# Loading the tail-tile numbers in pairs instead of eight at a time

### Which function is being tuned?

```python
def agg(emb):                                   # called twice; 12500 x 64
    a_input = jnp.concatenate([emb[head], emb[tail]], axis=-1)
    h = a_input @ fc_w.T + fc_b
    e = jnp.sum(h * relation_emb[edge_type], axis=-1)
    e = jnp.where(e > 0, e, 0.2 * e)
    w = softmax of e over the edges of one head
    return segment_sum(emb[tail] * w[:, None], head) + emb
```

### Which lines change?

In the tail phases a load of two tile numbers stands in front of each pair of groups, and the load of eight at the head of the chunk is gone. The head phases go on loading eight at a time; their call only gets the arguments of the new form.

```diff
-            def load_tiles(table, c):
+            def load_tiles(table, grp, count=2):
                 return nc.values_load_multi_w_load_instructions(
-                    table[:, bass.ds(c * CH, CH)], engines=[mybir.EngineType.PE], min_val=0, max_val=NT - 1,
+                    table[:, bass.ds(grp, count)], engines=[mybir.EngineType.PE], min_val=0, max_val=NT - 1,
                     skip_runtime_bounds_check_because="at most the last tile when made")[1]
...
                         c = 2 * i + u
-                        tiles = load_tiles(tail_tile, c)
                         if p == 0:
                             pe.wait_ge(t_built, c + 1)
...
                         for n in range(CH):
                             grp = CH * c + n
+                            if n % 2 == 0:
+                                tiles = load_tiles(tail_tile, grp)
                             at_least(pe, t_evac, QG * p + grp - 7 if not is_int(c, 0) else 0)
...
-                                                   table[:, bass.ds(tiles[n] * (3 * width) + k * width, width)],
+                                                   table[:, bass.ds(tiles[n % 2] * (3 * width) + k * width, width)],
...
-                        tiles = load_tiles(head_tile, m)
+                        tiles = load_tiles(head_tile, m * CH, CH)
```

### Where does the old version spend its time?

The page is one execution under the profiler, slowest core; times in us unless marked ns, Lnnn a source line. Parts: engine busy times, 40 slices in busy tenths (PEclk is TensorE's granted clock), DMA queues, the critical chain, the costliest instruction groups (busy, mean ns, idle before and its releaser), DMA issues.

```text
span 17294.5 us, 484347 instructions
## 1 busy us (share of the span) xinstructions
PE 11326.0 (65%) x137166; PEld 9030.7 (52%) x137167; DVE 12557.5 (73%) x42970; ACT 9081.5 (53%) x30201; POOL 9166.5 (53%) x9997
## 2 busy tenths in 40 slices
PE   4976666766674552555555476777777676777775
PEld 3666666666664551333333476555555575555554
DVE  6777777777773113888888788777777787777777
ACT  0077777777773332555555234555555334555554
POOL 0077777777777776555555001555555002555554
PEclk9978887778876665555555698555555797555555
DMA  1000000000005993555555587444444586444444
GB/s 60 0 3 2 2 2 2 2 2 2 2 2 194 360 367 97 187 185 186 186 187 169 152 280 240 144 144 142 144 143 133 192 278 213 143 142 144 145 144 126
DMA packets 1087008, 2269.86 MB, mean 131 GB/s; under 512 B 281027, under 2 KB 683843, under 8 KB 961092
## 3 DMA queue, kind: packets, MB, share of 16 engines
q1 hardware_dynamic: 811716, 1842.86, 31.3%
q0 software_dynamic: 273536, 407.45, 9.5%
HBM read 1445.60 MB, written 804.09 MB: 130 GB/s over the span
## 4 chain that ended last, share of the span: by engine, by line
issue 24%; POOL 20%; PE 11%; DVE 3%; ACT 1%; DMA 1%; DVEq 0%; POOLq 0%; SPq 0%; ACTq 0%
POOL arena L718 13%; PE bank L1775 8%; POOL arena L708 7%; PE bank L1851 1%; PE bank L1817 1%; PE bank L1807 1%; DVE arena L1263 1%; DVE arena L1451 1%; ACT arena L811 1%; PE bank L1891 0%; DVEq L1454 0%; DVE arena L1392 0%; PE bank L1886 0%; DMA arena<-emb_rows 0%; POOLq L707 0%
## 5 line engine op out<-in xcount | busy, mean ns | idle before, releaser
L682 POOL DMA_INDIRECT sorted_records<-arena x3232 | 3483.9, 1078 | 1861.5 <-DVE arena L1153 997.3
L718 POOL DMA_INDIRECT arena<-tail_rows,idx_c x2904 | 2867.9, 988 | 2958.7 <-DVE idx_c L1295 2307.4
L1851 PE MATMUL bank<-arena 128*128 128x65 bf16 x34560 | 2383.6, 242 | 2086.7 <-POOL arena L708 1964.1
L1851 PEld LDWEIGHTS bank<-arena 128*128 128x128 bf16 x34560 | 1973.2, 129 | 3047.4 <-issue 1650.2
L708 POOL TENSOR_TENSOR arena<-arena 128x260 bf16<-128x260 f32 x2880 | 1806.3, 627 | 2864.9 <-DVE arena L1451 2823.1
L855 ACT ACTIVATE arena<-arena,expo 128x65 f32<-128x65 f32 x11520 | 3036.8, 335 | 11.7
L1392 DVE CUSTOM_DVE_ANT_0 arena<-bank,arena 128x512 bf16<-128x512 f32 x2880 | 1983.3, 689 | 1110.2 <-PE bank L1817 759.8
L772 ACT ACTIVATE arena<-arena 128x98 bf16<-128x98 bf16 x9696 | 2774.5, 374 | 0.0
L1775 PE MATMUL bank<-arena 128*128 x34560 | 1950.7, 224 | 969.6 <-issue 711.3
L1775 PEld LDWEIGHTS bank<-arena 128*128 128x128 bf16 x34560 | 1869.7, 109 | 1050.9 <-issue 1023.5
L1817 PE MATMUL bank<-lg_rows,pick 24*128 24x512 bf16 x2880 | 1713.2, 595 | 589.8 <-issue 578.5
(11 more groups left out here) (271 smaller groups left out, 18407.0 us busy)
## 6 DMA issues: line engine op xcount, KB each, us to landing
tail_rows<-arena SPq DMA_DIRECT2D x360, 1056.0 KB
arena<-tail_one_hots SPq DMA_DIRECT2D x240, 1024.0 KB, 4.9
arena<-head_one_hots SPq DMA_DIRECT2D x240, 1024.0 KB, 6.9
arena<-edge_one_hots SPq DMA_DIRECT2D x960, 256.0 KB, 3.0
arena<-tail_lo_rows SPq DMA_DIRECT2D x120, 1024.0 KB
tail_one_hots<-arena SPq DMA_DIRECT2D x120, 1024.0 KB
arena<-head_lo_rows SPq DMA_DIRECT2D x120, 1024.0 KB
head_one_hots<-arena SPq DMA_DIRECT2D x120, 1024.0 KB, 9.4
```

The lines of the kernel that those rows point to most:

```text
L682: g.indirect_dma_start(out=rec_d, out_offset=bass.IndirectOffsetOnAxis(ap=dest8[k][:, s:s + 1], axis=0), in_=rec8[k][:, 4 * s:4 * s + 4], ...
L718: g.indirect_dma_start(out=gin[u * CH + n], out_offset=None, in_=rows_d, in_offset=bass.IndirectOffsetOnAxis(ap=idx_c[u % 2][:, n:n + 1], ...
L1851: ins = t.matmul(banks[5 + n % 2][:, 0:W0], edge_oh[n // 2][:, (n % 2 * R + r) * P:(n % 2 * R + r + 1) * P], cut, start=r == 0 and k == 0, ...
```

### How long did it take before?

| | |
|---|---|
| time, median of 3 (lowest to highest) | 17259.41 us (17254.58 to 17263.07) |
| the profiled execution, its time | 17296.21 us |
| its span | 17294.5 us |
| TensorE matmul busy | 11326.0 us (65%) |
| VectorE busy | 12557.5 us (73%) |
| ScalarE busy | 9081.5 us (53%) |
| GpSimd busy | 9166.5 us (53%) |
| tail phase 0, about 5424 to 6630 us | DMA share 0.92, granted TensorE clock 0.67 |
| tail phase 1, about 9757 to 10673 us | DMA share 0.84, granted clock 0.95 |
| tail phase 2, about 13560 to 14477 us | DMA share 0.83, granted clock 0.94 |

### Faster or slower?

New time over old: 1.0225, so slower.

The changed kernel took 17647.3 us (17635.99 to 17653.89, 6 runs) against 17257.0 us (17249.67 to 17263.37, 6 runs): a ratio of 1.0225, 95% interval 1.0213 to 1.0237, so 390 us are lost. The profiled execution of the kernel before was 39 us above its median, and its first tail product came 50 us later than in the profile after (5424.7 against 5375.0 us), by work that the change doesn't touch; so the two spans differ by 339.8 us only.

What follows compares the result with a forecast made beforehand. The prediction took TensorE, with all four register loads on its path, to bound the tail phases. It summed 17259 + 262 (phases 1 and 2) + 130 (phase 0) = 17650 us, with a range of 17240 to 18200.

Steps and rivals of the forecast that it cites:

- TensorE sets the pace in the tail phases: Tail phases: TensorE bounds each chunk; in phase 1 a chunk takes 7.6 us, of which VectorE is busy 6.5.
- 130 us on phase 0: Tail phase 0: slower stretched loads, counted half because slower chunks ease the DMA queues, add about 130 us over 120 chunks.
- Two values take 0.8 us: Tail-phase register loads: a load of two tile numbers estimated at 0.8 us, against 1.936 us for a load of eight.
- all per value: Lower bound for a tail-phase load: time only per value, so two take 0.48 us and the total stays.
- all latency: Upper bound for a tail-phase load: time all fixed, so two take 1.94 us and a chunk loses 5.8 us.
- the 0.74 us for two: Alternative load time from the skill page's 200 ns per register: 1.94 - 6 x 0.2; total some 70 us lower.
- 262 us for phases 1 and 2: Tail phases 1 and 2: 1.26 us more per chunk, 302 us over 240 chunks, less some 40 hidden.
- half of 2.6 us: Tail phase 0: pairs at 1.7 us each add 2.6 us per chunk; half counted, as DMA queues ease.
- A full-speed sequencer runs hardly ahead: TensorE, tail phase 1: at full clock loads hide little; weight loads stand still for 1.93 of a load's 1.936 us.
- the rival of the forecast: Tail phases: four short per-value loads hide behind queued products, saving about 0.5 us per chunk, 17130 us; faster had chance 0.18.
- took off 40: Tail phases 1 and 2: some 40 us of the 302 us added was expected to hide in slow stretches.

### Why the time came out as forecast, and its terms did not

**The main cause.** In tail phases 1 and 2 TensorE sets the pace, and its sequencer carries out nothing else while it loads registers. Four loads of two values, spread over a chunk, made TensorE's weight loads stand still for 2.98 us per chunk of phase 1, where the one load of eight made it 2.13; and the time in which the weight loads ran grew from 5.44 to 6.16 us. Two things make this up.

The first is that there are four loads, each with a stop and a restart. With all four put at the head of the chunk, where each took about 0.54 us, the kernel still took 17523 us beside 17271 for the kernel before. With the DMA store of the chunk's rows cut to an eighth, which leaves the loads short in both forms, the kernel with pairs (four loads of two) took 17408 us and the one with eights (one load of eight) 17242: 166 us for four loads against one.

The second is that loads spread over the chunk meet that store. A load of two that begins between about 0.4 us ahead of its first packet and 1.2 us behind it takes 1.66 us on the mean in place of 0.54. The loads of a chunk thus sum to 3.29 us, where the one of eight took 2.00. With the store cut to an eighth, the kernel with pairs took 17408 us in place of 17647, while the kernel with eights, its load standing at the end of the store or behind it, only gained 29 us. Half of what came back with the short store was time in which the weight loads no longer stood still, 0.50 us per chunk or some 120 us over 240 chunks. The other half, 0.52 us per chunk, went with a granted clock of 1.00 in place of 0.93. That the store stretches the loads is shown; what moved the clock is not, and so it stays open which of the two things weighs more.

**TensorE sets the pace in the tail phases: right for phases 1 and 2 only.** Both became longer with what was added on TensorE, by 188 and 177 us, while VectorE was busy for no longer than before. Phase 0 became 172 us longer too, but the head phase behind it waits for GpSimd's 960 gathers, which end later than the phase. With pairs in phase 0 alone the kernel took 17266 us beside 17271 for the kernel before. The forecast put 130 us on phase 0; the term is zero.

**Two values take 0.8 us, between all per value (0.48) and all latency (1.94): mis-sized.** Undisturbed they took 0.54 us. From 0.535 for two and 1.936 for eight, a value costs (1.936 - 0.535) / 6 = 0.23 us, and the fixed part is 0.535 - 2 x 0.23 = 0.07, if the time grows evenly with the number of values. This is nearly the bound of "all per value", at which the forecast would have seen no loss. The Trainium skill, page "Runtime: NRT & Kernel Launch", section "Instruction fetch mechanics", states about 200 ns per register; the trace agrees roughly, with 0.23 us, but the 0.74 us for two that the forecast estimated from it was too much, since it took all of the rest of a load of eight for a fixed part. That the mean load in phase 1 came to 3.29 / 4 = 0.82 us is a coincidence: it is made of short loads and of loads that met the row store, not of a long fixed part.

**The sum, 262 us for phases 1 and 2 and 130 for phase 0: right in total, by two errors.** Measured were 365 us and nothing, so it is luck that 17650 and 17647.3 us lie so close. The 130 us do not follow from their own working either: half of 2.6 us over 120 chunks is 156. Of the 1.58 us that a chunk of phase 1 lost, the stand-still of the weight loads makes 0.85 (2.98 - 2.13) and their slower running 0.72 (6.16 - 5.44). The forecast had only the loads. Most of the slower running lies at the start of each run: at the full clock 24 weight loads behind a register load take 1.40 us from first to last, and 96 in one run take 5.1, so four runs of 24 take 4 x 1.40 - 5.1 = 0.5 us longer. The rest, about 0.2 us, goes with the clock: the share of weight loads at the lower of the two rates rose from 8.5 to 13.4%, and each of these takes 0.04 us more.

**A full-speed sequencer runs hardly ahead: right at the full clock.** There some 0.36 us of weight loads are still queued when a load begins, but the next of them starts about 0.35 us after it ends. So one load costs about its own length, and the rival of the forecast, four short loads that hide and 17130 us, did not come to pass. At the lower clock level, 1.2 GHz, short loads did hide: of the 720 loads of two in phases 1 and 2 that the store did not stretch, 135 began there, with 0.64 us of weight loads queued on the mean, and for all but one of them the weight loads did not stop; the other 585 cost a stand-still of 0.61 us each on the mean. By these numbers these 135 hid some 80 us (135 x 0.61), an estimate, where the forecast took off 40.

**What stays open.** The rest of the loss, some 25 to 30 us, lies in the head phase behind tail phase 2, which took 2841 to 2849 us from the last tail product to the end in the three kernels with loads of two in phase 2, and 2815 to 2821 in the three with one load of eight there. It grows evenly along that phase (11 us by the 400th of GpSimd's gathers, 25 by the 800th); why was not tried. That it is the row store's start, and not its whole 3.5 us, that holds a load up is seen in the times at which loads begin; the mechanism behind it was not isolated. Nor was it tried what moved the granted clock, which was 0.95 with one load of eight, 0.93 with four loads spread, 0.90 with four at the head, and 1.00 with four spread and the short store.

### What carries over to other kernels?

Price a register load by the number of values (here 0.23 us each, and 0.07 besides), and keep it whole where the engine that loads sets the pace: splitting it saved nothing in the load itself, and every further load stopped the sequencer and, at the full clock, emptied the queue ahead of the products and needed a restart. Look at what DMA traffic is under way where the load will stand, above all the start of a store out of SBUF; a load that stood in a quiet place can fall into a busy one when it is moved. And when a sum of terms meets the measured time, check each term in its own stretch, as a stage that grew by 172 us may be worth nothing and another may be worth more than was thought.

### What did the runs show that was not expected?

- A load of two registers from SBUF took 0.53 to 0.55 us in quiet stretches and 1.5 to 1.8 us when it began from about 0.4 us ahead of to 1.2 us behind the first packet of a store out of SBUF; later in the same store it took 0.55 again. One-hot matrices coming in (8 KB packets) did not stretch the loads in phases 1 and 2: 320 loads that began while such packets moved, away from that start of a store, took 0.57 us on the mean.
- In phase 0, with a DMA share of 0.94 to 1.02, a load of eight took 4.1 us and a load of two 1.5 us at the median.
- Four short loads behind one another at the chunk's head went with a lower granted clock (0.90 against 0.95), after stand-stills of 2.69 us in place of 2.13; four stand-stills of about 0.6 us, with the short store, went with a clock of 1.00. What made the clock fall was not tried by itself.
